# The 16 turns of the attention loop written out on the four compute engines

## The diff under test

In `attend`, the loop over `TURNS` on GpSimd, VectorE, ScalarE and TensorE becomes a loop of Python, so the instructions of all 16 turns are written into the program, one turn after the other, and the targets of the semaphores are constants. The bodies are the same, and so are SyncE's loop and the other stages.

```diff
@@ gpsimd
-            with pool.Fori(0, TURNS) as i:
+            for i in range(TURNS):
                 for t in range(NB):
@@ vector
-            with dve.Fori(0, TURNS) as i:
+            for i in range(TURNS):
                 for t in range(NB):
@@ scalar
-            with act.Fori(0, TURNS) as i:
+            for i in range(TURNS):
                 for t in range(NB):
@@ tensor
-            with pe.Fori(0, TURNS) as i:
+            for i in range(TURNS):
                 for t in range(NB):
```

## The computation

```python
def xattn(q, k, v):
    qh, kh, vh = (split_heads(a @ W + b) for a, W, b in ((q, Wq, bq), (k, Wk, bk), (v, Wv, bv)))
    logits = einsum('bhqd,bhkd->bhqk', qh, kh) / sqrt(32)
    logits = logits + log(tril(ones) * 1e-09 + 1e-09)
    attn = softmax(logits)
    return merge_heads(einsum('bhqk,bhkd->bhqd', attn, vh)) @ Wo + bo

x = x + xattn(layernorm(x), ctx, ctx)
x = x + quant_ffn(layernorm(x))      # 512 -> 2048 -> gelu -> 512
```

## Baseline

| what | number |
| --- | --- |
| time, median of 3 runs | 3840.25 us |
| the profiled execution, and its span | 3834.96 us, 3833.2 us |
| PE, DVE, ACT, POOL busy, whole span | 93%, 66%, 56%, 43% |
| PE, DVE, ACT, POOL busy from 1400 to 1650 us, in the attention | 236.29, 170.63, 156.01, 176.66 of 250 us |
| granted TensorE clock from 1400 to 1650 us | 0.97 |
| starts of two ACT table loads in the attention, at L977, one a turn | 1270.38 and 1394.37 us |
| instruction queue q8, 1200 to 2600 us | 101 packets, 1.65 MB |
| instruction queue q8, whole span | 157 packets, 2.57 MB |
| PE idle before L1005 put down to "issue", whole span | 40.3 us |
| PE idle before L1028 put down to "issue", whole span | 27.2 us |

### Its profile

The page is one execution under the profiler, slowest core; times in us unless marked ns, Lnnn a source line. Parts: engine busy times, 40 slices in busy tenths (PEclk is TensorE's granted clock), DMA queues, the critical chain, the costliest instruction groups (busy, mean ns, idle before and its releaser), DMA issues. The chain is left out here.

```text
span 3833.2 us, 62897 instructions
## 1 busy us (share of the span) xinstructions
PE 3555.0 (93%) x19292; PEld 1365.2 (36%) x19292; DVE 2545.3 (66%) x4036; ACT 2149.2 (56%) x2484; POOL 1660.6 (43%) x813
## 2 busy tenths in 40 slices
PE   6999996999999999999999999996897999979999
PEld 3444441322222323222222222222443444434444
DVE  7777765766667666766676666764874444467775
ACT  3344432666666666656666656664664555556664
POOL 0000002767777767766677667776662111100000
PEclk8999996999999999999999999998998999989999
DMA  5444533131322223131323132223884444466562
GB/s 196 167 165 172 176 118 100 49 84 56 82 65 71 68 68 87 55 82 55 82 57 82 55 82 64 75 68 116 303 285 172 193 187 193 186 271 236 216 244 110
DMA packets 210984, 497.47 MB, mean 130 GB/s; under 512 B 37964, under 2 KB 71884, under 8 KB 184016
## 3 DMA queue, kind: packets, MB, share of 16 engines
q1 hardware_dynamic: 197748, 444.38, 35.1%
q10 hardware_dynamic: 13056, 50.33, 3.2%
HBM read 256.59 MB, written 186.14 MB: 116 GB/s over the span
## 5 line engine op out<-in xcount | busy, mean ns | idle before, releaser
L889 DVE TENSOR_REDUCE p_half_max<-p_scores 128x1 f32<-128x512 f32 x2096 | 1336.9, 685 | 602.6 <-PE p_scores L1005 587.9
L853 POOL TENSOR_TENSOR p_pair_sum<-p_probT 128x1024 f32<-128x1024 f32 x512 | 1203.9, 2351 | 601.0 <-ACT p_probT L977 601.0
L977 ACT ACTIVATE p_probT<-p_scoresT 128x1024 f32<-128x1024 f32 x1024 | 1014.2, 1023 | 552.0 <-PE p_scoresT L1025 278.6
L1005 PE MATMUL p_scores<-p_kq 96*128 96x512 f16 x2096 | 743.5, 395 | 103.5 <-issue 40.3
L1025 PE MATMUL p_scoresT<-p_kq 106*128 106x512 f16 x2048 | 658.1, 387 | 0.0
L1035 PE MATMUL p_acc<-p_probT,p_v 128*32 128x512 f32 x4112 | 522.1, 615 | 0.0
L1005 PEld LDWEIGHTS p_scores<-p_kq 96*128 96x128 f16 x2096 | 164.4, 98 | 875.2 <-DVE p_half_max L889 545.8
L1453 PE MATMUL p_acc<-p_hi,all_win 128*128 128x512 f16 x1024 | 389.9, 381 | 12.2 <-POOL p_lo L1358 12.2
L1453 PE MATMUL p_acc<-p_lo,all_win 128*128 128x512 f16 x1024 | 389.8, 381 | 0.0
L1404 DVE TENSOR_REDUCE p_high<-p_g 128x1 f32<-128x2048 f32 x64 | 146.3, 2286 | 246.9 <-ACT p_g L1435 246.9
L1435 ACT ACTIVATE p_g<-p_acc,p_b_in,p_alpha 128x512 f32<-128x512 f32 x256 | 193.8, 776 | 174.4 <-PE p_acc L1453 174.3
(11 more groups left out here) (187 smaller groups left out, 4271.8 us busy)
## 6 DMA issues: line engine op xcount, KB each, us to landing
h_s<-p_g SPq DMA_DIRECT2D x64, 1024.0 KB, 3.9
p_h<-h_s SPq DMA_DIRECT2D x64, 1024.0 KB, 8.1
p_kq<-p_hi_lo SPq DMA_DIRECT2D x396, 128.0 KB, 2.4
p_x<-x SPq DMA_DIRECT2D x33, 1024.0 KB, 8.5
p_oT<-oT_s SPq DMA_DIRECT2D x36, 512.0 KB, 4.5
p_raw<-kT_s SPq DMA_DIRECT2D x34, 512.0 KB, 4.6
p_raw<-qT_s SPq DMA_DIRECT2D x34, 512.0 KB, 5.5
p_raw<-xnT_s SPq DMA_DIRECT2D x17, 1024.0 KB, 6.5
```

Of the source, the lines that this page charges most:

```text
L853: pool.tensor_tensor(pair_sum[:, p % 2, j:j + 2, :], probT[:, p % 2, j:j + 2, 0, :], probT[:, p % 2, j:j + 2, 1, :], ALU.add).then_inc(s_p ...
L889: dve.tensor_reduce(half_max[:, par, j * 4 + n // 2, n % 2:n % 2 + 1], scores[:, u % 2, :], axis=AX.X, op=ALU.max, negate=True).then_inc(s ...
L977: act.activation(probT[:, p % 2, j, :, :], scoresT[:, j % 2, :, :], ACT.Exp).then_inc(s_exp, 1)
L1005: pe.matmul(scores[:, u % 2, :], kq[par][0:QK, 1, j, (t % 2 * 4 + qt) * P:(t % 2 * 4 + qt + 1) * P], kq[par][0:QK, 0, j, half * CH:(half + ...
```

## Timing with the edit

Change in run time: -2.7%.

| | before | after |
| --- | --- | --- |
| time, median of 4 runs | 3840.35 us | 3735.51 us |
| lowest and highest | 3836.24, 3841.72 us | 3733.09, 3738.48 us |
| the profiled execution, and its span | 3834.96, 3833.2 us | 3737.62, 3735.8 us |
| instructions in the trace | 62,897 | 55,200 |
| granted TensorE clock, 1400 to 1650 us | 0.97 | 1.00 |

The ratio is 0.9729, with a 95% interval of 0.9712 to 0.9746: 105 us faster. The profiled execution of before is not one of its four.

A forecast was written before the change was run, and what follows sets the result against it. The prediction took TensorE to set the attention's pace; 101 us for loop-backs and about 5 us for arithmetic, off the 3840.35 us before, gave 3734 us, range 3705 to 3775 us, with chance 0.91 of being faster.

The forecast's parts named there:

- The loop-back: Attention, TensorE's turn end: 14.10 us between products with ones against 7.39 inside a turn, so 6.71 us, 15 times, 101 us.
- two pauses and slow matmuls: At an attention turn end PE stands still 2.78 us, then 1.43 us, and runs its first matmuls at 0.63 us each.
- The arithmetic for the waits: Constant semaphore targets in the attention take away arithmetic ahead of the waits, counted as about 5 us saved.
- The other three engines: At the attention's turn end they jump at the same place as TensorE; no separate size given.
- ScalarE's table load: The load of each attention turn goes, but falls inside the 6.71 us of the loop-back.
- Nor should operands come late.: Attention: mid-turn hands over the other kq buffer in the same order, and PE's waits show none for it.
- The danger on the other side: Attention: straight code not fetched ahead, PE pausing 1.43 us at nine packets in 16 turns, 206 us, ending near 3945 us; slower 0.05.

## Review

### Why the prediction was right, and where two terms were wrong

The main cause of the measured 105 us is TensorE's own jump back at the end of a turn of the attention. Its loop body, 1645 instructions, is so long that the code at its head has to be fetched anew: at each of the 15 turn ends one packet of TensorE's code begins within the branch and a second just behind it. The branch takes 3.84 us, against 0.21 us in TensorE's loops of 524 to 703 instructions in the same kernel, and TensorE is the engine that sets the pace there. Across a turn end it is 14.55 us from one product with ones, the last matmuls of a step, to the next; with the loop written out it is 7.39. With TensorE's loop alone written out the kernel took 3733.98 us, all of the saving; with the three other loops written out and TensorE's kept it took 3841.32 us, nothing of it. A jump over a few instructions, put into the written-out code, took 0.21 us, and a loop of the last stage, stretched from 524 instructions to about 2096, took 3.71 us for its jump instead of 0.21. The Trainium skill, in "Runtime: NRT & Kernel Launch", section "Instruction fetch mechanics", says that a taken branch whose target is outside the pages at hand has to wait for a fetch, and that straight code is fetched ahead. The trace agrees with both: 3.84 against 0.21 us, and no matmul of the written-out attention waits for issue. On the size the measurement differs from the page, which speaks of a window of 2 pages, 512 instructions, and elsewhere in the section of room for 2048 on TensorE: bodies of 703 and about 1096 came back in 0.21 us, one of 1645 did not.

The prediction gave 3734 us, and the median is 3735.5. Point by point:

- **The loop-back.** It was priced at 6.71 us from one turn end and counted 15 times, 101 us. The mechanism was right, and the size a little low: over all 15 the step across a turn end takes 14.55 us against 7.39, so 7.16 us each and 107 us.
- **What the 7.16 us hold.** The prediction named two pauses and slow matmuls and did not divide the sum. The pauses were 40.3 and 27.2 us over 15 turn ends, 4.50 us each. The first is the branch, as far as no queued matmuls cover it; the second comes with the second code packet, and is read as the wait for it, which no run tests apart. The remaining 2.66 us are the half-speed clock: with pauses of the same kind but no far jump, the clock fell at all 15 turn ends and the kernel took 3849.67 us, while pauses of about 2.1 us that left the clock at full speed cost about their length (2.20 us a step). The size fits too. At one turn end the granted clock was 0.97 and 0.55 in two stretches of 7 us, 3.4 us of full speed lost, about 0.7 of them while PE stood still anyway; the 2.6 left, an estimate from these clocks, stand against 2.50 us that its step took beyond its pauses (14.10 - 7.39 - 2.78 - 1.43). After the change the granted clock is 1.00 in the attention, where it was 0.97.
- **The arithmetic for the waits, "about 5 us".** Wrong: it was worth nothing. Away from the turn ends and the two transfers below, the steps of a turn have the same lengths before and after, 7.15, 7.35, 7.39 and 7.59 us, to 0.01 us, though the trace holds thousands of register instructions fewer. No step waited for them.
- **The other three engines, which "jump at the same place".** They do, but in 0.04 to 0.06 us, and writing them out changed nothing (ratio 1.0002). ScalarE's table load was rightly given no price of its own.
- **"Nor should operands come late."** This step failed. The operands of the score matmuls lie in two buffers, kq, of which a queue on SyncE fills one with twelve transfers while TensorE reads the other; twice in a turn TensorE goes over to the other one. The prediction argued that the middle of a turn hands over without a wait. It does, but with little to spare, which the waits do not show: in the kernel before the last piece landed at 1219.39 us in one such middle, and the buffer was first read 1.0 us behind the product that began at 1218.97, so 0.6 us later. After the change PE waits for kq at 6 of the 16 first handovers of a turn and at 5 of the 16 second ones:

```profile
PEld p_scores L1005 <- DMA p_kq<-p_hi_lo: 22.3, 22, 1.7
```

This is the view of waits of after, 1200 to 2600 us; PEld's waits partly overlap running matmuls, and PE's own steps grew by less, from 7.35 to 7.56 us at the first handover of a turn and to 7.51 at the second on average, (0.21 + 0.16) x 16 = 6 us in all. What the change did to the first handover is in the queue's timeline, of before and then of after:

```profile
1268.37 8.64 SPq L729 DMA_DIRECT2D p_kq<-p_hi_lo  x12
```

```profile
1245.20 7.76 SPq L729 DMA_DIRECT2D p_kq<-p_hi_lo  x12
```

The twelve issues begin at the same place after the turn's last product, 5.63 us (from 1262.74) and 5.65 us (from 1239.55). But the product after which the new buffer is first read starts 15.86 us behind the first issue in the kernel before (at 1284.23) and 9.12 us behind it after (at 1254.32), and the read comes 1.0 us later. The last piece lands 9.50 us behind the first issue, 0.6 us ahead of the read: the jump back had hidden a transfer that now lands just as it is needed, and late whenever an issue takes longer than usual (0.60 us in the median, 1.9 at most). So it is at this handover of after, the second of its turn (the queue, the code packets from 1773 to 1782 us, and the wait of PE):

```profile
1773.04 9.11 SPq L729 DMA_DIRECT2D p_kq<-p_hi_lo  x12
```

```profile
q8 instruction: 1, 0.02, 1.1%
```

```profile
1783.98 0.61 PE L1005 MATMUL p_scores<-p_kq 96*128 96x512 f16 x2 [0.76 <-DMA p_kq<-p_hi_lo]
```

The lost pause does not explain the second handover, which had 0.6 us to spare before as well. What changed there is when TensorE's code comes. In the kernel before a packet of q8 falls into the transfer at each of the 15 turn ends, where the pause hides it, and into none of the 16 in mid-turn; with straight code the packets fall anywhere. In the attention of after eleven of the 372 kq issues take longer than 0.70 us (1.27 to 1.92), a packet of q8 begins within each of them or up to 0.3 us ahead, and they are in the eleven late handovers. That a packet delays an issue is read from this coincidence; no run moved the packets alone. The runs bear out that the two handovers differ: with ten short jumps at each turn end, which made it 2.30 us longer again, and with two pauses as long as those of before, the first handover was always back at 7.35 us and the second was still late in 6 of 16 turns; with TensorE's loop kept and the other three written out, neither was ever late.

- **The danger on the other side, straight code that is not fetched ahead.** It did not come: q8 moved 105 packets instead of 157, and no matmul waits for "issue" in the attention of after.

The sum of the terms as measured is 107 - 6 = 101 us, and the attention from the first to the last product with ones of the trace is 102 us shorter in the profiled executions. The medians differ by 105 us, and 4 us is within what executions of one kernel differ by (3733.09 to 3738.48 us after). The profiled executions as a whole differ by 97 us: the other stages, which are unchanged, took 5 us longer in that of after, which is not explained. The prediction's 106 us came so near by luck as well: a loop-back priced 6 us too low stands against 5 us for arithmetic that is worth nothing and 6 us for late transfers that it denied.

### What to carry to other kernels

Look up the loop's own branch in the trace, for each engine: a jump of 0.2 us can be left, one of 4 us on the engine that sets the pace is worth what its array stands still for it plus what the clock loses behind it (7.16 us a turn here, but 0.22 in the last stage, where matmuls were queued), and only that engine's loop need be written out. Price such a change from one fixed instruction to the same instruction a step later, across the turn end and inside the turn, since pauses alone miss the slow matmuls (4.50 of 7.16 us here). And before a regular pause is taken out, ask what finishes during it, and what else keeps its beat: here one transfer had finished in the pause, and another, with 0.6 us to spare, showed no wait as long as the code packets came elsewhere.

### What the runs showed of the hardware

- A pause of PE does not always have the same price. Single pauses of 2.12 to 2.21 us at a turn end left the clock at full speed at 14 of 15 ends and cost about their length (2.20 us a step); at the fifteenth, with a pause of 2.15 us, the clock fell to half and the step took 1.4 us more. Pauses of 2.87 and 2.19 us on average, with two score matmuls between them, brought it to half speed at all 15, and cost 7.68 us a step, 2.6 more than the pauses (15.07 - 7.39; 43.0/15 + 32.9/15 = 5.06).
- A long branch is not always a pause of the array. In the attention a branch of 3.84 us left PE idle for 2.69 us on average before the first matmul; in the last stage one of 3.71 us opened a gap of 0.22 us, since the sequencer had run ahead and matmuls went on starting for 2.9 us of the branch.
- Code is fetched anew in each turn when the body is long, about nine packets a turn in the attention of before, so the written-out program of 16 turns fetched less than the loop did (105 packets against 157).
- Code and data meet in the queues: an issue of a kq transfer took 0.60 us in the median and 1.27 to 1.92 us in the eleven cases of after in which a code packet of TensorE began in it or up to 0.3 us ahead.
